# Constant products on TensorE between the tiles of two gather passes, and one PSUM bank less in each

## The edit

Behind each product of pass one PE makes two products of the identity with itself, 128 by 128, float32, into bank 4. The window of banks for the sums shrinks from 5 to 4 in pass one and from 4 to 3 in pass three. The small products of the next group are made behind the fourth product of a group and no longer ahead of its first. In pass three PE makes two such products in each of the eight parts of a slot and one behind each tile's product, into bank 5. Nobody reads them.

```diff
--- before.py
+++ after.py
@@ -446,7 +446,7 @@
 
         g_base = [[0] * RING]
         RA = 32
-        WIN = 5
+        WIN = 4
 
         def columns_in(bank):
 
@@ -454,6 +454,11 @@
             nc.vector.tensor_copy(numbers[:, 0:P], iota_n[:, :])
             return numbers, nc.vector.tensor_copy(numbers[:, P:P + NREL], iota_r[:, :])
 
+
+        def keep_awake(bank, n):
+
+            for _ in range(n):
+                nc.tensor.matmul(PS[bank][:, 0:P], ident[:, :], ident[:, :], start=True, stop=True)
 
         def aggregate0():
             names = "lo_in0 lo_in1 lo_in2 lo_in3 oht_ready oh_ready z_terms z_ready w_ready rows_ready products added dve act".split()
@@ -581,7 +586,7 @@
                             elif part == 5:
                                 step(nc.vector.tensor_scalar(pen[:, :, :], cB[:, :, :], BIG, -BIG, ALU.mult, ALU.add))
 
-                        numbers, copied = columns_in(WIN)
+                        numbers, copied = columns_in(5)
                         step(copied)
                         one_hots(0)
                         one_hots(1)
@@ -623,15 +628,16 @@
 
                         terms(0)
                         for g in range(NH):
-                            if g + 1 < NH:
-                                terms(g + 1)
                             pe.wait_ge(oh_ready, g + 1)
                             for u in range(HB):
+                                if u == WIN and g + 1 < NH:
+                                    terms(g + 1)
                                 t = g * HB + u
                                 pe.wait_ge(rows_ready, t + 1)
                                 if t >= WIN:
                                     pe.wait_ge(added, t - WIN + 1)
                                 nc.tensor.matmul(PS[t % WIN][:, 0:F + 2], oh[:, g % 2, u, :], grow[:, t % RA, :], start=True, stop=True).then_inc(products, 1)
+                                keep_awake(WIN, 2)
             gathers_done(ET, RA)
 
         def finish0():
@@ -1289,7 +1295,7 @@
                     nc.vector.tensor_scalar(self.fac[:, :], self.fac[:, :], -1.0, None, ALU.add).then_inc(self.fm_ready, 1)
 
         R2 = 40
-        WIN2 = 4
+        WIN2 = 3
 
         def aggregate2():
             names = "lo_in0 lo_in1 lo_in2 lo_in3 oht_ready oh_ready terms_ready sums_done rows_ready products added zeroed dve".split()
@@ -1432,9 +1438,11 @@
                             for j in range(8):
                                 if 1 <= b <= NBT:
                                     sm.pe(pe, b - 1, j, sums_done, min(NH, 2 * b))
+                                keep_awake(5, 1)
                                 g = 2 * b + j // 4
                                 if j % 4 == 2 and g < NH:
                                     terms(g)
+                                keep_awake(5, 1)
                                 for t in range(c * NB + 2 * j, c * NB + 2 * j + 2):
                                     if 2 * j < weighed(c):
                                         if t % HB == 0:
```

## What the kernel has to compute

```python
h = node_feats @ W                                # pass one: two heads of 128
logits = s_l[src] + s_r[dst]
e = jnp.exp(-jax.nn.leaky_relu(logits, negative_slope=ALPHA))
row_sum = jax.ops.segment_sum(e, src, num_segments=N)
h_prime = jax.ops.segment_sum(e[:, None] * h[dst], src, num_segments=N)
...
scores = h_src @ a_s + h_tgt @ a_t                # pass three: one head of 256
mx = jnp.maximum(jax.ops.segment_max(scores, tgt, num_segments=N), -1000000000.0)
ex = jnp.exp(scores - mx[tgt])
se = jax.ops.segment_sum(ex, tgt, num_segments=N)
agg = jax.ops.segment_sum(h_src * attn_weights[:, None], tgt, num_segments=N)
```

## The kernel as it stood

| what | before |
|---|---|
| time, median of 3 runs | 4171.14 us (4164.95 to 4171.98) |
| the profiled execution: its own time, its span | 4163.71 us, 4161.6 us |
| PE / PEld / DVE / ACT / POOL busy share of the span | 75% / 51% / 67% / 50% / 65% |
| mean granted clock of PE | 0.838 of full |
| products of pass one (L634): first and last start | 73.5 us, 631.5 us |
| products of pass three (L1445): first and last start | 1539.3 us, 2089.4 us |

### One profiled run, no edit

The page is one execution under the profiler, slowest core; times in us unless marked ns, Lnnn a source line. Parts: engine busy times, 40 slices in busy tenths (PEclk is TensorE's granted clock), DMA queues, the critical chain, the costliest instruction groups (busy, mean ns, idle before and its releaser), DMA issues. The chain is left out here.

```text
span 4161.6 us, 53064 instructions
## 1 busy us (share of the span) xinstructions
PE 3127.9 (75%) x11623; PEld 2125.1 (51%) x11623; DVE 2808.0 (67%) x7131; ACT 2087.9 (50%) x6027; POOL 2698.7 (65%) x2236
## 2 busy tenths in 40 slices
PE   5666663777767547888767888888879788888883
PEld 4444442454444325555534666666654566666662
DVE  4556557555544557777664788888876588888886
ACT  3544442111112223333342778878770588888785
POOL 4777763777760047777504888888840788888880
PEclk8777876989988766666678999999989899999996
DMA  4645454777772045444427999999955999999993
GB/s 143 136 127 135 132 114 149 229 228 237 229 200 79 17 123 131 134 132 132 83 81 188 188 194 189 191 190 191 188 92 168 193 192 196 193 192 192 188 174 83
DMA packets 379283, 661.07 MB, mean 159 GB/s; under 512 B 59314, under 2 KB 161699, under 8 KB 378980
## 3 DMA queue, kind: packets, MB, share of 16 engines
q0 software_dynamic: 190208, 406.78, 51.1%
q1 hardware_dynamic: 184660, 247.08, 19.0%
q10 hardware_dynamic: 4112, 3.83, 0.3%
HBM read 582.15 MB, written 75.33 MB: 158 GB/s over the span
## 5 line engine op out<-in xcount | busy, mean ns | idle before, releaser
L1707 POOL DMA_INDIRECT t_kv<-kv_tab,srcT x880 | 1407.6, 1600 | 392.1 <-issue 256.9
L1892 PE MATMUL bank<-t_kv,t_oh 128*128 128x260 f32 x1760 | 537.2, 421 | 100.4 <-ACT t_oh L1832 63.9
L1316 POOL DMA_INDIRECT grow<-h_tab,srcT x440 | 418.3, 951 | 220.1 <-issue 101.1
L1864 PE MATMUL bank<-we,t_aT 128*128 128x256 f32 x1760 | 517.8, 422 | 17.1 <-DMA t_aT<-attrT_tab 16.8
L484 POOL DMA_INDIRECT grow<-h_tab,srcT x440 | 420.9, 957 | 164.0 <-issue 93.8
L1875 PE MATMUL bank<-H,t_ohT 128*128 x1760 | 503.0, 412 | 23.6 <-DVE t_ks L1738 23.1
L783 POOL DMA_INDIRECT grow<-x_tab,srcT x440 | 416.1, 946 | 153.5 <-issue 96.9
L1851 ACT ACTIVATE t_kv<-t_kv 128x64 f32<-128x64 f32 x1760 | 461.6, 333 | 0.2 <-DVE t_kv L1754 0.2
L1778 DVE TENSOR_TENSOR acc<-acc,bank 128x260 f32 x880 | 369.2, 420 | 112.0 <-DVE acc L1778 80.5
L1892 PEld LDWEIGHTS bank<-t_kv,t_oh 128*128 128x128 f32 x1760 | 306.3, 200 | 267.1 <-ACT t_oh L1832 115.2
L1875 PEld LDWEIGHTS bank<-H,t_ohT 128*128 128x128 f32 x1760 | 366.3, 209 | 90.6 <-issue 31.6
(11 more groups left out here) (400 smaller groups left out, 4962.1 us busy)
## 6 DMA issues: line engine op xcount, KB each, us to landing
t_aT<-attrT_tab SPq DMA_DIRECT2D x110, 512.0 KB, 7.0
lob<-lo_tab SPq DMA_DIRECT2D x110, 256.0 KB, 3.6
arow<-in_edge_attr SPq DMA_DIRECT2D x440, 64.0 KB
attrT_tab<-aT SPq DMA_DIRECT2D x55, 512.0 KB, 3.4
t_lob<-lo_tab SPq DMA_DIRECT2D x110, 256.0 KB, 6.8
grow<-h_tab,srcT POOLq DMA_INDIRECT x880, 2.8
t_kv<-kv_tab,srcT POOLq DMA_INDIRECT x880, 6.9
kv_tab<-kv SPq DMA_DIRECT2D x8, 1290.0 KB, 5.3
```

The lines of the kernel that those rows point to most:

```text
L1316: nc.gpsimd.indirect_dma_start(out=grow[:, t % R2, :], out_offset=None, in_=h2_tab, in_offset=bass.IndirectOffsetOnAxis(ap=srcT[:, t:t + 1 ...
L1707: nc.gpsimd.indirect_dma_start(out=kv[:, t % UB, :], out_offset=None, in_=kv_tab, in_offset=bass.IndirectOffsetOnAxis(ap=srcT[:, t:t + 1], ...
L1864: mm = nc.tensor.matmul(PS[p % 2][:, v * F:(v + 1) * F], aT[:, g % 3, u * P:(u + 1) * P], we[:, :], start=True, stop=True)
L1892: nc.tensor.matmul(PS[4 + t % WIN3][:, 0:LHW], oh[:, t // HB % 2, t % HB, :], kv[:, t % UB, F:KVW], start=True, stop=True).then_inc(produc ...
```

## Expected

The prediction took PE, with two constant products per tile, to replace the gathers as limit of both passes: 90 to 100 us more in pass one and 90 to 110 in pass three, about 190, giving 4360 us, 8 in 10 within 4225 to 4480.

## On the chip

Run time went up by 0.73%.

The changed kernel takes 4197.66 us (median of 9 runs, 4186.96 to 4205.57) against 4165.48 us of the kernel before beside it (10 runs): a ratio of 1.0073, 95% interval 1.0062 to 1.0085, some 30 us slower. The profiled execution took 4194.72 us with a span of 4192.6 us, against 4163.71 us and 4161.6 us before; in the two traces the difference is 31 us.

The account below looks back on a forecast made before the run.

Parts of the forecast that it names:

- the PE work on which the forecast rested: Both passes: two constant products per tile, 0.72 us; with real product and terms PE needs 1.39 us per pass-one tile.
- the sum: Whole kernel: pass one 90 to 100 us more, pass three 90 to 110, about 190 us together, 4171 to 4360.
- The gathers set the pace of both passes, so a higher clock brings nothing: Passes one and three: gathers pace them at 1.25 to 1.3 us per tile; only the drain after the last can shrink.
- A constant product costs 0.36 us and a real one 0.59 us of PE: Both passes: PE prices from busy time per record; a constant 0.31 to 0.38 us, say 0.36, two 0.72 per tile.
- PE becomes the limit of pass one, about 12 us a group, 90 to 100 us more: Pass one: 11.1 us of PE per group of eight, about 12 with the wait, against 10.2, over 55 groups.
- The moved terms add a wait of 0.8 us: Pass one, behind product four: the fifth product waits for DVE's logits and first add, some 0.8 us per group.
- PE becomes the limit of pass three, 90 to 110 us more: Pass three: PE needs 23.4 us per sixteen tiles against 20.2, plus some softmax waits, over 27.5 slots.
- terms and softmax pieces: Pass three: 2.5 us of PE per sixteen tiles, beside 9.4 us of products and 11.5 of constants.

## Review

### Why the prediction was wrong

The prediction had the direction right and the size wrong: 4360 us, and 4225 at the lower end of its range, against 4197.66 us. The direction came out right in part by luck: at the prices that the traces show, the PE work on which the forecast rested fits under the gathers in both passes, and what made the kernel slower, a fall of the clock behind a new wait, was no term of the sum.

The main cause of the 30 us is in pass one, and it takes two parts of the change together. The small products for the next group's logits (the terms) were moved behind a group's fourth product; PE then stops in nearly every group, for 2.05 us as a rule (52 stops, 121.4 us in all), until DVE has made the logits and the first add. The constant products (those of the identity, which nobody reads) fill the rest of the group, so that a group takes 9.52 us if PE comes back at full clock and about 11.2 us if it comes back at half clock. The mean is 10.48 us against 10.20 us before and 10.11 us for the eight gathers, which makes 15 us over 54 groups. The backlog is paid after the last gather: the last product starts 36.1 us behind it, 17.5 before. With the terms put back ahead of the group's first product and all constants left in, the kernel took 4175.32 us (1.0015 times the kernel before); without the constants but with the terms in their new place 4170.43 us (1.0001 times); with the stop filled by seven more constants 4177.65 us (1.0019 times). Each takes away one of the conditions (the stop, the constants, the idle time in the stop), and the greater part of the loss goes with it. Some 4.5 us of pass one are the constants' own: with them the last product starts 12.8 to 13.1 us after the last logits, in the three kernels that have them, and 8.3 to 8.9 us in the three that have none in this pass.

The steps of the prediction, one by one:

- *The gathers set the pace of both passes, so a higher clock brings nothing.* Right for the kernel before and for pass three; in pass one the changed loop is a little slower than the gathers. The granted clock rose from 0.78 to 0.93 in pass one and from 0.68 to 1.00 in pass three, and neither pass became shorter. The one place where a higher clock could gain, the drain from the last gather to the last product, grew: from 17.5 to 36.1 us in pass one and from 41.3 to 45.4 us in pass three.
- *A constant product costs 0.36 us and a real one 0.59 us of PE.* This is the step that failed. At full clock they cost 0.22 and 0.44 us: the timeline shows a product, its two constants and the next product starting 0.44 us apart. The prediction had divided busy time by records, in stretches whose granted clock was 0.90 to 0.92 and not full, and had taken 0.36 us for a constant from a range of 0.31 to 0.38. And a burst of two records shows 0.60 us of busy time where the next work starts after 0.44 us, and a burst of four shorter ones 0.61 us where it starts after 0.44: each short burst counts the end of its last record, which overlaps what comes next. Together that made the price of the real products a third too high and of the constants two thirds. The Trainium skill states in "TensorE: Matmul & The Clock Gate", section "Wait — 56ns, not 53.3ns?", that back-to-back matmuls start N / 2.4 GHz + about 2.5 ns apart at the full clock. Two such steps of 258 columns take by it, as an estimate, 2 x (107.5 + 2.5) = 220 ns, and of 128 columns 2 x (53.3 + 2.5) = 112 ns. The trace has a record of the real product every 0.22 us and of the constants every 0.11 us, which agrees if one float record stands for two such steps; no row shows the steps singly.
- *PE becomes the limit of pass one, about 12 us a group, 90 to 100 us more.* The limit did move to the loop of PE and DVE, but a group grew by 0.28 us and not 1.8: 8 x 0.88 us of tiles and 2.4 us from the terms to the fifth product are 9.4 us at full clock. The pass grew by 19.5 us.
- *The moved terms add a wait of 0.8 us.* The place was right and the size too small: 2.05 us of idle PE in nearly every group. What the sum left out is what the wait brings, half-clock products for 3.4 us after nearly every second stop, which make such a group 1.7 us longer. This small term turned out to decide the sign, as the loop at full clock (9.52 us) is under the gathers' 10.11 us.
- *PE becomes the limit of pass three, 90 to 110 us more.* Wrong, by the same prices. Sixteen tiles hold 16 x 0.44 us of products and 32 x 0.22 us of constants, 14.1 us, and with 2.5 us of terms and softmax pieces, the prediction's own figure, 16.6 us where the gathers take 20.2. The pass ran at a granted clock of 1.00 and grew by about 4 us in the trace, and by 3 us with three banks and no constants; with the change in pass three alone the kernel took 4174.35 us, 1.0009 times the kernel before (0.9999 to 1.0018).

What stays open: with four banks and all constants, but the terms in their old place, most of the loss was gone, so the bank less is not enough for it. Whether the terms' new place is enough with five banks was not run. By the kernel's order the fifth product would then not wait for the first add, and the sixth would; but the constants need a bank to write that no other engine reads, and there is none over with five banks for the sums. Pass one explains 19.5 us in the traces and pass three about 4; the rest, 7 us, lies in other stages and may be the difference between two single executions. The kernels with the stop avoided and with it filled remain 5 and 9 us above the kernel before. Their traces put 4.7 and 5.9 us of that into pass one, mostly behind the last logits, and 3 to 5 us into pass three. Why pass three grows by some 3 us with three banks was not tested.

### What to carry to other kernels

Extra work on an engine that waits is free only while the whole loop, with the waits that its order imposes, stays under the stage's pace; so look first at the waits as the place for it, and not at the gaps between pieces that follow each other anyway. Here work added in the wait gained some 20 us on top of the constants between the tiles; work in the wait alone was not run. Look for what two harmless edits do together: here the constants without the moved terms left the time within 0.2% of before, the moved terms without the constants too, and both together cost 0.7%. Price a product by the distance of starts in a burst at full clock, not by busy time over the count, and check where the last consumer starts after the last producer: a deep ring hides a slower loop until the pass ends.

### What was not expected of the hardware

The half clock came back after idle stretches of only 2.05 us, and not after each one: the same stop was followed by full-clock products (0.67 us) in one group and by half-clock ones (1.20 us, granted clock 0.50) in the next, for 3.4 us, in regular alternation for long stretches of the pass. From 90 to 640 us the trace holds 22 stretches at half clock. With the stop cut to 0.38 us by constants inside it, 5 were left. The Trainium skill tells in "TensorE: Matmul & The Clock Gate", section "HAM oscillation — how this bites in real kernels", that PE falls back to the half clock in waits between bursts and starts the next burst cold. The trace agrees, with a wait for a PSUM bank in the place of that section's wait for a DMA. It differs in that the waits of that section's example are longer and each is followed by a cold burst; here waits of 2.05 us were enough, and only about every second one was.

In pass three, where PE's stops between 1800 and 1840 us are 0.2 to 1.4 us long, the constants held the granted clock at 1.00 through a stretch of 200 us, where it had been 0.68; the pass gained nothing by it.
